# Attention and routed experts on one core: a moved order of work, first-batch casts on ScalarE, and batch 1 projected ahead of batch 0

## What was changed

Batch 1 is normalised, transposed, and its queries and keys projected, rotated and partly cut ahead of batch 0, instead of in its first quarters; the tables for the first batch go. For batch 0 ScalarE makes the casts to bf16 and VectorE only subtracts, queries and keys taking turns. Statistics of the rows of later batches are spread. In every batch the maxima are transposed two steps earlier, the rotation is split into `sine_product` and `rotate` with two places of their own, normalisation for the batch after the next comes one to two quarters earlier, its transposes and query projection come three places earlier, and the transposes and logits of the batch before come one place later. At the end, expert quarters (a fourth of one tile's expert products) are placed elsewhere between the transposes, the logits and the one-hot products; the closing masks are found with one operation less.

```diff
-EARLY = 2
+EARLY = 1
...
-        ("v", 3), ("u", 3), ("mx", 0), ("v", 1), ("v", 2), ("u", 4), ("c", 0), ("x", 1), ("u", 5),
+        ("mx", 0), ("v", 3), ("u", 3), ("v", 1), ("v", 2), ("u", 4), ("c", 0), ("x", 1), ("u", 5),
...
 EXTRAS = {(0, 1): ("k", 1), (1, 1): ("yT", -1), (1, 2): ("proj", -1), (1, 3): ("v", 1),
-          (2, 4): ("xnT", 2), (3, 0): ("q", 2), (3, 1): ("xn2T", -1), (3, 2): ("logits", -1)}
+          (2, 1): ("xnT", 2), (2, 2): ("q", 2), (3, 2): ("xn2T", -1), (3, 3): ("logits", -1)}
 TURN = [i ^ 16 for i in range(32)]
-ROTATE = {(3, "u", 2): (0, 2), (0, "c", 4): (1, 1)}
-CUT = {(3, "c", 1): (0, 0, 2), (0, "x", 0): (0, 1, 1), (0, "c", 1): (0, 2, 1),
+PRODUCT = {(2, "c", 5): (0, 2), (0, "c", 2): (1, 1)}
+ROTATE = {(2, "c", 7): (0, 2), (0, "c", 4): (1, 1)}
+CUT = {(3, "v", 1): (0, 0, 2), (3, "c", 4): (0, 1, 2), (0, "c", 1): (0, 2, 1),
        (1, "x", 0): (1, 0, 1), (1, "v", 1): (1, 1, 1), (1, "c", 1): (1, 2, 1)}
-SUBTRACT = {(3, "c", 5): (0, 0, 2), (0, "u", 2): (0, 1, 1), (1, "u", 2): (1, 0, 1), (1, "u", 3): (1, 1, 1)}
-NORMALIZE = {(2, "u", 1): (0, 3, 2), (2, "c", 4): (3, 4, 2)}
+SUBTRACT = {(3, "c", 1): (0, 0, 2), (3, "c", 5): (0, 1, 2), (1, "u", 2): (1, 0, 1), (1, "u", 3): (1, 1, 1)}
+NORMALIZE = {(0, "c", 7): (0, 2, 2), (1, "c", 7): (2, 4, 2)}
 PART_ORDER = [(0, 0), (0, 1), (0, 2), (1, 0), (1, 1), (1, 2)]
 
-FIRST_EXTRAS = {(0, 1): ("xnT", 1), (0, 2): ("q", 1), (0, 3): ("k", 1), (1, 3): ("v", 1)}
-FIRST_ROTATE = {(0, "c", 4): (0, 1), (0, "x", 4): (1, 1)}
-FIRST_CUT = {(1, "x", 0): (0, 0, 1), (1, "v", 1): (1, 0, 1), (1, "c", 1): (1, 1, 1), (1, "u", 6): (0, 1, 1),
-             (1, "x", 3): (1, 2, 1), (1, "c", 7): (0, 2, 1)}
-FIRST_SUBTRACT = {(1, "u", 2): (1, 0, 1), (1, "u", 3): (0, 0, 1), (1, "c", 1): (0, 1, 1), (1, "u", 6): (1, 1, 1)}
-FIRST_ORDER = [(0, 0), (1, 0), (1, 1), (0, 1), (1, 2), (0, 2)]
+FIRST_K = {(0, 1), (0, "c", 2), (0, "c", 4)}
+FIRST_STATISTICS = {(0, "x", 3): 5, (1, "x", 2): 6, (1, "c", 3): 7}
+PRESENT = 4
 
 STATISTICS2 = (1, "c", 3)
 RSTD2_AT = (2, "x", 0)
-NORMALIZE2 = {(2, "c", 1): (0, 2), (2, "c", 6): (2, 4)}
-
-
-def planned(steps, first):
+NORMALIZE2 = {(2, "c", 7): (0, 2), (3, "v", 1): (2, 4)}
...
-EXTRAS_OF = planned(EXTRAS, FIRST_EXTRAS)
-ROTATE_OF = planned(ROTATE, FIRST_ROTATE)
-CUT_OF = planned(CUT, FIRST_CUT)
-SUBTRACT_OF = planned(SUBTRACT, FIRST_SUBTRACT)
-NORMALIZE_OF = planned(NORMALIZE, {})
+EXTRAS_OF = planned(EXTRAS, FIRST_K)
+PRODUCT_OF = planned(PRODUCT, FIRST_K)
+ROTATE_OF = planned(ROTATE, FIRST_K)
+CUT_OF = planned(CUT)
+SUBTRACT_OF = planned(SUBTRACT)
+NORMALIZE_OF = planned(NORMALIZE)
...
-            for n in range(3):
-                store_part(sp, 0, 0, 0, n)
+            for w, n in ((0, 0), (1, 0), (0, 1), (1, 1), (0, 2)):
+                store_part(sp, 0, 0, w, n)
...
-                    for w, n in PART_ORDER if bt.prev else FIRST_ORDER:
+                    for w, n in PART_ORDER:
...
             last.then_inc(first_full, 1)
+            pe.wait_ge(ln_rstd, 2)
+            warm_up(8)
+            xn_transposed(1)
+            pe.wait_ge(misc_free, BANK_TURN["xnT", 1] + 1)
+            pe.wait_ge(first_turned, 2)
+            pe.matmul(CH[0], WQKV[:, 0:C], XNT[:, :], start=True, stop=True).then_inc(first_full, 1)
+            pe.matmul(CH[2], WQKV[:, C:2 * C], XNT[:, :], start=True, stop=True).then_inc(first_full, 1)
             pe.wait_ge(later_weights, 48)
-            pe.wait_ge(built, 8)
+            pe.wait_ge(built, 9)
             pe.wait_ge(stored[1], 48)
...
             experts_next(4 * DENSE_END - 8)
             column_sums(0, 5)
-            experts_next(4)
+            experts_next(1)
...
             xn2_transposed(B - 1)
+            experts_next(2)
             logits(B - 1)
+            experts_next(1)
...
-                if j in (5, 11, 17, 23):
+                if j in (4, 8, 12, 16, 20, 24):
                     experts_next(1)
-            experts_next(4 * (B * TB - STORED))
+            experts_next(4 * (B * TB - STORED) - 2)
...
             xn_taken(0)
-            act.wait_ge(built, 8)
+            act.wait_ge(ident_loaded, 16)
+            act.activation(IDB[:, :], IDF[:, :], ACT.Copy).then_inc(built, 1)
+            for i in range(3):
+                cut(0, i, 0)
+                cut(1, i, 0)
+            store_part(act, 0, 0, 1, 2)
+            act.wait_ge(built, 9)
             act.wait_ge(first_full, 5)
             spread_v(VP[0][:, :].rearrange("p (t v) -> p t v", t=TB)[:, :, VS:VS + 2 * H * VS],
                      FIRSTB[4].rearrange("p (a c) -> p a c", a=TB))
-            for n in range(3):
-                store_part(act, 0, 0, 1, n)
             act.wait_ge(stored[1], 48)
             first_rows(act, 1, 0, 2)
             first_rows(act, 1, 2, PAIRS)
+            xn_taken(1)
+            cut(0, 0, 1)
+            cut(0, 1, 1)
...
-            def rotate(w, b):
+            def sine_product(w, b):
                 pool.wait_ge(misc_free, BANK_TURN["qk"[w], b] + 1)
                 pool.nop(nofuse=True)
                 pool.tensor_tensor(TS[w][:, :], TS[w][:, :], ROPE[:, 2 * w + 1, :], ALU.mult)
+
+            def rotate(w, b):
...
-            rstd(3, ln_stats, MV[:, TB:], RSTD[:, TB:], None, ln_rstd)
-            pool.drain()
-            normalize_x(0, TB, 1)
+            rstd(2, ln_stats, MV[:, TB:2 * TB], RSTD[:, TB:2 * TB], None, ln_rstd)
+            rstd(3, ln_stats, MV[:, 2 * TB:(PRESENT + 1) * TB], RSTD[:, 2 * TB:(PRESENT + 1) * TB], None, ln_rstd)
+            for w in range(2):
+                pool.wait_ge(first_turned, 3 + w)
+                pool.nop(nofuse=True)
+                pool.tensor_tensor(TS[w][:, :], TS[w][:, :], ROPE[:, 2 * w + 1, :], ALU.mult)
+                rotate(w, 1)
+            subtract(0, 0, 1)
+            subtract(0, 1, 1)
...
+                        if (s, kind, i) in PRODUCT_OF[bt.b]:
+                            sine_product(*PRODUCT_OF[bt.b][s, kind, i])
...
+                        if not bt.prev and (s, kind, i) == RSTD2_AT:
+                            rstd(3 + B - 1 - PRESENT, ln_stats, MV[:, (PRESENT + 1) * TB:], RSTD[:, (PRESENT + 1) * TB:], None,
+                                 ln_rstd)
+                            pool.drain()
...
-            dve.wait_ge(ident_loaded, 16)
-            dve.tensor_copy(IDB[:, :], IDF[:, :])
-            early = TB * EARLY + TB
-            dve.wait_ge(x_second, 16 * EARLY)
-            statistics([X[:, t, :] for t in range(TB, early)], ST[:, TB:early], MV[:, TB:early], ln_stats)
-
             dve.wait_ge(weights, 48)
 
             def first_turn(i):
                 dve.wait_ge(first_full, i + 1)
-                if i == 2:
-                    dve.wait_ge(resid[0], 1)
-                last = dve.tensor_tensor((TC, TS)[i % 2][0][:, :], FIRSTB[i], ROPE[:, i, :], ALU.mult)
+                last = dve.tensor_tensor((TC, TS)[i % 2][i // 2][:, :], FIRSTB[i], ROPE[:, i, :], ALU.mult)
                 if i % 2 == 1:
                     last.then_inc(first_turned, 1)
 
             def first_sum(w):
                 dve.wait_ge(first_turned, w + 1)
-                dve.tensor_tensor(RES[w][:, :], TC[0][:, :], TS[0][:, :], ALU.add).then_inc(resid[w], 1)
-
-            def first_cut(w, i):
-                dve.wait_ge(resid[w], i + 1)
-                dve.tensor_copy(PARTS[w][:, i, :], RES[w][:, :]).then_inc(part[w], 1)
+                dve.tensor_tensor(RES[w][:, :], TC[w][:, :], TS[w][:, :], ALU.add).then_inc(resid[w], 1)
 
             def first_subtract(w, i):
                 dve.wait_ge(part[w], i + 1)
                 dve.tensor_tensor(RES[w][:, :], RES[w][:, :], PARTS[w][:, i, :], ALU.subtract).then_inc(resid[w], 1)
 
+            def second_turn(w):
+                dve.wait_ge(first_full, 6 + w)
+                dve.tensor_tensor(TC[w][:, :], CH[2 * w], ROPE[:, 2 * w, :], ALU.mult)
+                dve.stream_shuffle(TS[w][:, :], CH[2 * w], TURN).then_inc(first_turned, 1)
+
+            def later_statistics(lo, hi):
+                tiles = slice(TB * lo, TB * hi)
+                statistics([X[:, t, :] for t in range(TB * lo, TB * hi)], ST[:, tiles], MV[:, tiles], ln_stats)
+
             first_turn(0)
             first_turn(1)
             first_sum(0)
-            first_cut(0, 0)
-            first_subtract(0, 0)
             first_turn(2)
-            first_cut(0, 1)
-            first_subtract(0, 1)
             first_turn(3)
-            first_cut(0, 2)
             first_sum(1)
-            first_cut(1, 0)
-            first_subtract(1, 0)
-            first_cut(1, 1)
-            first_subtract(1, 1)
-            first_cut(1, 2)
+            for i in range(2):
+                first_subtract(0, i)
+                first_subtract(1, i)
+            dve.wait_ge(x_second, 16)
+            later_statistics(1, 2)
             dve.wait_ge(tables, 32)
             dve.tensor_copy(RANKC[:, :], SMALL[:, T:T + 2 * B * E - 2])
             dve.tensor_copy(TOKEN[:, :], SMALL[:, 0:T])
-
```

(44 more changed lines are left out.)

## The program it belongs to

```python
x = L0_attn_x                                            # (8, 512, 128)
x = x + _L0_attn_ref(_layernorm(x), W_attn, W_proj)      # q, k rotated; softmax(q k' / sqrt(8)), causal
n = _layernorm(x)
gates = sinkhorn(n @ gate_w)                             # 8 iterations, clipped logits
gv, idx = top_k(swapaxes(gates), 64)                     # 64 rows for each expert
out = einsum(n[idx], experts) * (gv > 0.5)
y = zeros_like(x).at[idx].set(out)                       # the last expert that takes a row wins
return x + y
```

## The kernel as it stood

| what | value |
|---|---|
| time, median of 3 runs | 476.46 us (476.22 to 477.99) |
| the profiled execution: its own time, its span | 476.29 us, 474.5 us |
| TensorE, VectorE, ScalarE, GpSimd busy | 401.5, 391.9, 281.9, 238.1 us |
| TensorE, VectorE, ScalarE, GpSimd busy in the stretch 161.50 to 203.50 us (42.00 us) | 38.17, 35.93, 32.93, 26.93 us |
| granted TensorE clock: 0 to 43.5 us, 43.5 to 77.6 us, 161.5 to 203.5 us | 0.73, 0.89, 1.00 |
| expert matmuls in the chain at 387.35 us, ahead of the last batch's transposes at 389.07 us | 1.73 us |

### Its profile

How to read it: one execution, slowest core, us unless ns; L and a number is a source line. 1 busy time by engine, 2 the same in 40 slices (tenths; PEclk the granted TensorE clock), 3 DMA queues, 4 the chain that set the end, 5 groups by cost and what they waited for, 6 DMA issues and landing times.

```text
span 474.5 us, 9669 instructions
## 1 busy us (share of the span) xinstructions
PE 401.5 (85%) x3019; PEld 229.3 (48%) x3019; DVE 391.9 (83%) x1615; ACT 281.9 (59%) x519; POOL 238.1 (50%) x400
## 2 busy tenths in 40 slices
PE   4338887988999898989989899999998988898973
PEld 3122343444445454544545454454554476686752
DVE  6958766888798789879878898888898677699895
ACT  1001585878777787877877787878778551352000
POOL 3232684667566766656676665664335210000584
PEclk9765899999999999999999999999999997997898
DMA  8780035116116221611522170143000206660255
GB/s 267 217 186 6 34 110 125 57 68 144 57 36 153 48 79 68 146 56 35 145 57 79 47 165 26 66 119 84 23 2 1 67 16 261 233 223 7 45 114 137
DMA packets 32470, 45.20 MB, mean 95 GB/s; under 512 B 2593, under 2 KB 26466, under 8 KB 30946
## 3 DMA queue, kind: packets, MB, share of 16 engines
q1 hardware_dynamic: 27218, 41.04, 29.7%
q10 hardware_dynamic: 3184, 2.62, 2.1%
q0 software_dynamic: 2016, 0.92, 1.6%
HBM read 20.39 MB, written 24.12 MB: 94 GB/s over the span
## 4 chain that ended last, share of the span: by engine, by line
PE 50%; DVE 17%; ACT 9%; POOL 8%; issue 7%; POOLq 3%; DMA 3%; SPq 1%; DVEq 0%; ACTq 0%
PE PVB L494 13%; PE ROWB L469 10%; PE CHB L482 9%; ACT YS L733 7%; PE MB L534 5%; POOL YS L854 5%; POOL XN L826 3%; PE MB L526 3%; PE MB L502 3%; PE ROWB L627 2%; POOLq L835 2%; PE CHB L627 2%; PE MB L515 2%; DVE CHB L1221 2%; DMA X<-in_x 1%
## 5 line engine op out<-in xcount | busy, mean ns | idle before, releaser
L926 DVE CUSTOM_DVE_ANT_0 JUNK<-ROWB,TRI 128x384 bf16<-128x384 f32 (+3 forms) x512 | 220.4, 484 | 42.2 <-PE ROWB L469 40.6
L733 ACT ACTIVATE YS<-CHB 128x512 f32<-128x512 f32 x320 | 172.9, 612 | 37.6 <-PE CHB L482 36.9
L854 POOL TENSOR_SCALAR_AFFINE_SELECT YS<-YS 128x256 f32<-128x256 f32 x256 | 101.9, 408 | 118.0 <-ACT YS L733 111.9
L469 PE MATMUL ROWB<-YS 96*128 96x384 bf16 (+3 forms) x512 | 121.6, 310 | 8.5 <-DMA YS<-parts_scratch 3.7
L482 PE MATMUL CHB<-YS 104*128 104x384 bf16 (+3 forms) x512 | 115.6, 302 | 14.1 <-ACT YS L733 13.1
L494 PE MATMUL PVB<-YS,VP 128*32 128x512 f32 (+3 forms) x1024 | 94.0, 441 | 8.0 <-POOL YS L854 7.6
L469 PEld LDWEIGHTS ROWB<-YS 96*128 96x128 bf16 x512 | 42.9, 99 | 82.9 <-DVE MX L926 46.6
L693 ACT ACTIVATE YS<-MB 8x1024 bf16<-8x1024 bf16 x32 | 32.5, 1016 | 62.8 <-PE MB L515 62.8
L482 PEld LDWEIGHTS CHB<-YS 104*128 104x128 bf16 x512 | 43.9, 98 | 46.0 <-ACT YS L733 26.2
L892 POOL DMA_INDIRECT X<-expert_outputs,IDX x14 | 21.9, 1562 | 60.2 <-issue 60.2
L494 PEld LDWEIGHTS PVB<-YS,VP 128*32 128x32 f32 x1024 | 34.1, 108 | 35.5 <-POOL YS L854 25.0
(11 more groups left out here) (135 smaller groups left out, 471.7 us busy)
## 6 DMA issues: line engine op xcount, KB each, us to landing
YS<-parts_scratch SPq DMA_DIRECT2D x28, 384.0 KB, 6.6
expert_outputs<-YS SPq DMA_DIRECT2D x14, 512.0 KB
parts_scratch<-PARTS SPq DMA_DIRECT2D x15, 384.0 KB, 2.4
parts_scratch<-PARTS SPq DMA_DIRECT2D x15, 256.0 KB, 2.1
X<-in_x SPq DMA_DIRECT2D x8, 256.0 KB, 5.6
xn_scratch<-XN2S SPq DMA_DIRECT2D x8, 256.0 KB, 2.0
XS<-xn_scratch SPq DMA_DIRECT2D x8, 256.0 KB, 2.9
parts_scratch<-PARTS SPq DMA_DIRECT2D x15, 128.0 KB, 1.7
```

The lines of the kernel that those rows point to most:

```text
L469: last = pe.matmul(ROWP[BANK[u]][:, col:col + keys], QP[par][0:ROWS_K, pair, P * qb:keys], KZ[par][i % 2][0:ROWS_K, pair, 0:keys], start=T ...
L733: act.activation(PT[s % 2][:, c, :], CH[BANK[c]], ACT.Exp).then_inc(exp_done, 1)
L854: pool.affine_select(out=v, in_=v, pattern=[[0, 2], [1, P]], compare_op=ALU.is_ge, fill=0.0, base=0, channel_multiplier=-1).then_inc(causa ...
L926: last = dve.tensor_tensor_reduce(out=JUNK[BANK[u]][:, col:col + n], in0=ROWP[BANK[u]][:, col:col + n], in1=TRI[:, T - n:T], scale=1.0, sc ...
```

## On the chip

New time over old: 0.9688, so faster.

The changed kernel took 462.04 us (median of 4 runs, 460.08 to 462.39), the kernel before 476.34 us beside it: a ratio of 0.9688 with a 95% interval of 0.9655 to 0.972. That is 14.3 us less, 13.3 to 16.4 by the interval. The profiled execution took 461.97 us, its span is 460.2 us.

The account below looks back on a forecast made before the run. It took a serial VectorE chain to bound the start-up and a TensorE close to full the steady batches. Sum: 476.5 - 3 (start) - 4 (batch 0) - 6 (six batches) - 1 (end) = 462.5 us, range 455 to 470.

Parts of the forecast that it names:

- Start, forecast 3 us: Start-up: last cast about 4 us earlier, part lost to batch 1's work ahead of first scores; 3 us gained.
- Batch 0, forecast 4 us: Batch 0: projecting and rotating batch 1 inside it costs five extra microseconds; moving that in front gains 4 us.
- Middle batches, forecast 1 us in each of six: Steady batches: splitting rotation and normalising earlier saves about 1 of 1.7 us of TensorE waits each; 6 us in all.
- End, forecast 1 us: End: putting the last batch's transposes ahead of three expert quarters gives about 1 us.
- The way to the other side: All 32 quarters: earlier transposed maxima stall TensorE half a microsecond each, returning 16 us, time about 478; slower 0.05.

## Afterwards

### Why the prediction was right, and where it was not

The forecast was 462.5 us with a range of 455 to 470, and 462.04 us was measured, 14.3 us under the kernel before. The gain has three causes of 4 to 5 us each: the preparation of batch 1 no longer stands inside batch 0, the order inside the batches is new, and the start is shorter. The first makes the largest piece in one place and is the main cause of the outcome in that sense: from its first exponential to that of batch 1, batch 0 took 40.2 us instead of 46.7, 6.6 of the 14.3 us. With that part alone undone batch 0 took 47.3 us, and the kernel 466.5 us, 4.4 more. The new order did not shorten batch 0, since with the whole order of before put back it still took 39.9 us; nor did the clock, since its first quarter took 15.3 us at a granted clock of 0.93 with that work in it, and 10.0 us at 0.77 without.

That piece is not all gain. The preparation has its price ahead of batch 0: without it the first row maxima came at 31.1 us, 1.8 us earlier than in the changed kernel, and 3.3 us earlier than in the run with only the maxima early, whose last cast came at nearly the same time (21.3 against 21.5 us). So the move is worth the 4.4 us that undoing it cost, and not 6.6. With batch 1 inside batch 0 the first exponential came at 41.3 us instead of 46.3 in the kernel before: the other moves ahead of it (casts on ScalarE, statistics later, queries and keys in turn, and the earlier maxima) are worth about 5 us, by one profile, and no run told them apart. The order inside the batches gave 4.5 us between like points of the two traces (1.4 in five middle batches, 3.1 in the last two), and with it alone put back the kernel took 467.3 us, 5.3 more.

- **Start, forecast 3 us: 3.2.** The step was that the last cast comes 4 us earlier and part is lost to batch 1's projections ahead of the first scores. The cast came 4.0 us earlier (24.28 to 20.29 us); the first scores 2.4, the first exponential 3.2. Both halves of the step held.
- **Batch 0, forecast 4 us: 6.6.** Right in kind, too small. The forecast counted the excess of three quarters over a middle batch, which leaves out that a first batch, with no values of an earlier one to multiply, can be shorter than a middle one (40.2 against 41.7 us in the changed kernel; that the missing values are the reason is argued); and it took only 4 of the 5 us that it saw. Five of the 6.6 us lie in the first quarter (15.0 to 10.0 us) and two in the third (13.1 to 11.1). The first quarter's five come from the preparation: with batch 1 inside batch 0 again it took 15.3 us, in which GpSimd normalised and rotated before it zeroed the triangles that TensorE needed. In the third, the chain of the kernel before shows TensorE idle for 2.3 us ahead of the score rows of batch 1, whose reload was issued from 69.9 us on and took 4.5 to 7.5 us to land (start us, us, what):

```profile
77.05 2.27 issue
79.32 0.38 PE ROWB L469
```

These two microseconds belong to no single move: the quarter took 11.1 us with batch 1 inside batch 0 but the new order, and 11.4 us with the old order but batch 1 ahead.

- **Middle batches, forecast 1 us in each of six: 0.28 in each of five. This step failed.** It took the 1.0 and 0.7 us that TensorE waited for GpSimd as time to be had. The waits did go (0.3 and 0), and others of 1.1 us for the maxima and 0.6 us for VectorE's rotation took their place. Even the longest wait, 1.7 us for ScalarE's exponentials, which the forecast did not count, fell to 0.6; of 3.8 us of waits in all 3.0 were left. Four kernels show how close the next limit was: with the order of before a middle batch takes 41.97 us, with only the maxima earlier 42.28, with only the other moves 42.59, with both 41.66. Each move alone makes a batch longer, both together make it shorter; how one makes room for the other is argued from the waits.
- **The last two batches were not told apart, and gave 3.1 us.** They hold no preparation of a batch after the next. There the other moves give 2.1 to 2.5 us and the earlier maxima 0.7 to 1.1, whichever came first. So the 6 us forecast for the order became 4.5, most of it where it was not looked for.
- **End, forecast 1 us: nothing. This step failed too.** It was that the last batch's transposes come ahead of three expert quarters (a quarter is a fourth of one tile's expert products). Measured from the last quarter of attention, the logits of the last batch were ready only 0.2 us earlier (22.5 to 22.2 us). The stretch to the first top search became 1.4 us shorter all the same, mostly because three expert quarters in the first Sinkhorn round took 1.5 us at full clock instead of 2.9 at half clock; that the change brought this about is not shown. Two more expert quarters among the one-hot products, at 1.06 us each, made that stretch 1.6 us longer (8.9 to 10.5 us), and what stands behind it became only 0.3 us shorter. With the places of the expert quarters put back the kernel took 461.1 us, which cannot be told from 462.0.
- **The way to the other side** was that the earlier maxima stall TensorE half a microsecond in each of 32 quarters, 16 us. They do stall it, 8.0 us in all instead of 2.3, and ScalarE's wait for them fell from 62.8 to 15.3 us at the same time (to 39.4 with the maxima late and all else changed).

The mechanism of the start and of batch 0 was right, but that the sum came within half a microsecond was luck, since errors cancelled: batch 0 gave 2.6 us more than forecast, the order 1.5 less, the end 1 less. That the last two batches gain more because they prepare no later batch is argued from the steps they lack; no run took the preparation out of a middle batch.

### What to carry to other kernels

Work for the next stage that was slipped into the first, still unfilled stage stood on its critical path here, and moving it gave about as much as all trimming of the stages behind, in which TensorE is busy for 38 of 42 us: look at the first stage too. A wait seen in a steady stage does not say what its removal gives: here waits of 1.0 and 0.7 us shrank to 0.3 and nothing, and the batch became 0.28 us shorter. Ask which wait ends just behind it, and try moves in pairs, since two that each cost time may gain together. Filler work put among short, serial steps is worth it only if what follows would otherwise wait for it.

### What the runs showed of the hardware

TensorE's clock in the start differed from run to run for the same opening instructions. The first query projection in the timeline of the run with the end put back, and of the changed kernel, two kernels that do not differ before the end:

```profile
10.65 1.10 PE L563 MATMUL ROWB<-XNT,WQKV 128*128 128x512 f32 x2 [0.78 <-ACT XNT L700]
...
11.58 1.02 PE L563 MATMUL ROWB<-XNT,WSWAP 128*128 128x512 f32 x2
```

```profile
10.65 2.04 PE L563 MATMUL ROWB<-XNT,WQKV 128*128 128x512 f32 x2 [0.78 <-ACT XNT L702]
...
12.48 1.61 PE L563 MATMUL ROWB<-XNT,WSWAP 128*128 128x512 f32 x2
```

It took 1.10 us in the one and 2.04 us in the other, at a granted clock of 1.00 and 0.50 (from 10.6 to 11.6 us), the two levels of 2.4 and 1.2 GHz; the instructions ahead of it, 18 warm-up transposes and the transposes of batch 0, were the same. The serial chain behind it passed this on: the first exponential came at 41.87 and 43.07 us. The Trainium skill says in "TensorE: Matmul & The Clock Gate", section "Part 1: The HAM clock gate", that half rate is the default and that the point of its release varies from run to run; on the second point these two traces agree, with 1.2 us between them. So differences of 1 to 2 us between single runs of such a kernel say nothing of its order; the marks inside the batches do, where the clock is granted in full. It is not in full everywhere behind the start: it fell to half in the second quarter of batch 0 with batch 1 inside it (57.0 to 63.8 us), and in the first Sinkhorn round of the kernel before (392.4 to 399.2 us), and both entered comparisons made above.
